# A recurrent step whose candidate is summed in the aggregate's PSUM bank, one step later

**Profile.** The page is one execution under the profiler, slowest core; times in us unless marked ns, Lnnn a source line. Parts: engine busy times, 40 slices in busy tenths (PEclk is TensorE's granted clock), DMA queues, the critical chain, the costliest instruction groups (busy, mean ns, idle before and its releaser), DMA issues.

```text
span 241.1 us, 5928 instructions; the slowest of 8 cores (238.3 to 241.1 us)
## 1 busy us (share of the span) xinstructions
PE 203.9 (85%) x2288; PEld 132.3 (55%) x2288; DVE 194.5 (81%) x577; ACT 144.9 (60%) x311; POOL 77.3 (32%) x81
## 2 busy tenths in 40 slices
PE   6398998888999777777877999968989999999960
PEld 1144543445444445556766566645556767876760
DVE  1698999999899986588799999775766779787873
ACT  4036555666655574579787876667645556655650
POOL 3113343433349581111212111059910020121252
PEclk9999999999999997999999999999999999999996
DMA  6970000000000000000000013311000000000112
GB/s 92 384 205 7 3 0 0 3 0 1 3 1 0 0 3 0 0 0 3 3 1 0 0 36 86 81 35 35 5 3 5 3 4 4 0 0 0 46 49 81
DMA packets 4251, 7.13 MB, mean 30 GB/s; under 512 B 640, under 2 KB 2432, under 8 KB 4096
## 3 DMA queue, kind: packets, MB, share of 16 engines
q1 hardware_dynamic: 4224, 6.76, 9.5%
HBM read 4.14 MB, written 1.05 MB: 22 GB/s over the span
## 4 chain that ended last, share of the span: by engine, by line
PE 44%; DVE 30%; ACT 9%; issue 9%; DMA 3%; POOL 3%; DVEq 1%; POOLq 0%
DVE norm_z L156 4%; PE bankG L1514 3%; PE bankF L1279 3%; DVE gru_rn L532 3%; DVE gru_split L489 3%; DVE gru_state L563 3%; DMA x_sb<-in_x 3%; ACT att_probs L762 3%; PE bankH L1514 2%; DVE gru_kept L558 2%; DVE norm_stats L121 2%; DVE gru_split L487 2%; PE bankH L1290 2%; PE bankC L166 2%; DVE gru_arg L536 2%
## 5 line engine op out<-in xcount | busy, mean ns | idle before, releaser
L145 POOL TENSOR_TENSOR norm_rstd<-norm_vareps,minus_half 128x4 f32<-128x4 f32 x16 | 17.0, 1060 | 56.6 <-DVE norm_vareps L131 56.6
L121 DVE BATCH_NORM_STATS2 norm_stats<-x_sb 128x6 f32<-128x128 f32 x64 | 13.9, 280 | 5.5 <-DMA x_sb<-in_x 5.2
L580 POOL TENSOR_TENSOR gru_zh<-gru_z,gru_state 128x512 f32<-128x512 f32 x8 | 10.2, 1270 | 20.9 <-ACT gru_z L460 20.9
L156 DVE TENSOR_SCALAR norm_z<-x_sb,norm_mv,norm_rstd 128x128 f32<-128x128 f32 x48 | 14.4, 363 | 0.7 <-POOL norm_rstd L145 0.6
L145 POOL TENSOR_TENSOR ffn_norm_rstd<-ffn_norm_vareps,minus_half 128x4 f32<-128x4 f32 x4 | 4.1, 1024 | 30.5 <-DVE ffn_norm_vareps L131 30.5
L1434 POOL TENSOR_TENSOR ffn_rstd<-ffn_vareps,minus_half 128x4 f32<-128x4 f32 (+1 forms) x5 | 4.9, 980 | 18.9 <-DVE ffn_vareps L1639 18.7
L580 POOL TENSOR_TENSOR gru_zh<-gru_z,gru_first 128x512 f32<-128x512 f32 x4 | 5.1, 1270 | 18.1 <-ACT gru_z L460 18.1
L457 ACT ACTIVATE gru_r<-bankD,b_rz 128x512 f32<-128x512 f32 x6 | 4.1, 688 | 10.5 <-PE bankD L368 10.5
L1514 PE MATMUL bankG<-pack,ffn_hidden 128*128 128x128 f32 x80 | 10.0, 280 | 0.5 <-ACT ffn_hidden L1547 0.5
L467 ACT ACTIVATE gru_n<-gru_arg,b_in 128x512 f32<-128x512 f32 x12 | 8.7, 722 | 2.8 <-DVE gru_arg L536 2.6
L1279 PE MATMUL bankF<-attn_probs,v 128*17 128x128 f32 x256 | 10.3, 276 | 0.0
(11 more groups left out here) (384 smaller groups left out, 777.6 us busy)
## 6 DMA issues: line engine op xcount, KB each, us to landing
pack<-in_pack SPq DMA_DIRECT2D x1, 1030.5 KB, 8.7
x_sb<-in_x SPq DMA_DIRECT2D x4, 256.0 KB, 9.3
adj<-in_adj SPq DMA_DIRECT2D x4, 256.0 KB, 9.4
attn_turned<-barred SPq DMA_DIRECT2D x8, 96.0 KB, 2.1
out<-ffn_xo SPq DMA_DIRECT2D x3, 256.0 KB, 2.4
wt_gru_pack<-in_gru_pack SPq DMA_DIRECT2D x1, 579.0 KB, 7.9
attn_turned<-barred SPq DMA_DIRECT2D x8, 64.0 KB, 2.7
row_pack<-in_row_pack SPq DMA_DIRECT2D x1, 384.0 KB, 10.5
```

The costliest lines, as they stand in the source:

```text
L121: nc.vector.bn_stats(norm.stats[i % 2][:, g, :], x[:, graph(g)])
L145: nc.gpsimd.tensor_tensor(norm.rstd[s][:], norm.vareps[s][:], w["minus_half"][:], ALU.pow).then_inc(norm.rstd_ready, 1)
L156: inst = nc.vector.tensor_scalar(z[:, graph(g)], x[:, graph(g)], norm.mv[s][:, g, 0:1], norm.rstd[s][:, g:g + 1], ALU.subtract, ALU.mult)
L580: nc.gpsimd.tensor_tensor(zh[s][:], z[s][:], h_of(k, s)[:], ALU.mult).then_inc(zh_ready, 1)
```

**Starting point.**

| what | us |
|---|---|
| time, median of 3 runs | 243.26 (242.63 to 243.4) |
| time of the profiled execution | 242.9 |
| its span, slowest core | 241.1 |
| r * (h_n + b) of step 0 starts | 20.14 |
| r * (h_n + b) of step 11 starts | 86.20 |
| last new state starts | 90.29 |
| one tanh (L467), mean | 0.722 |
| one product (1 - z) * n (L558), mean | 0.687 |
| busy share over the span: TensorE, VectorE, ScalarE, GpSimd | 85%, 81%, 60%, 32% |

**Computes.**

```python
A = (adj != 0)
for i in range(3):
    aggr = A^T @ (h @ weight[i])
    gi, gh = aggr @ w_ih.T + b_ih, h @ w_hh.T + b_hh
    r = sigmoid(i_r + h_r)
    z = sigmoid(i_z + h_z)
    n = tanh(i_n + r * h_n)
    h = (1.0 - z) * n + z * h
```

**Patch.** The product r * (h_n + b) is written into the PSUM bank of the aggregate once the aggregate has been split; the three candidate matmuls of step c are added onto it by TensorE in step c+1, behind that step's aggregation, and z's and n's state products come behind both. The sum on VectorE is gone, tanh reads and writes the bank, and (1 - z) * n is done as (z - 1) * n, subtracted from z * h, with GpSimd's 1 - z gone. The aggregation takes all high parts and then all low parts, each with its own wait, and the two banks for the transposes change places.

```diff
--- before.py
+++ after.py
@@ -301,18 +301,17 @@
     A = mk.sb("A", [P, GRAPHS, P], F16)
     first, state = sb2("first", [P, NB]), sb2("state", [P, NB])
     split, nodes, agg = (sb2(n, [P, 2, NB], F16) for n in ("split", "nodes", "agg"))
-    r, z, keep, n = (sb2(k, [P, NB]) for k in ("r", "z", "keep", "n"))
-    rn, arg, kept, zh = (sb2(k, [P, NB]) for k in ("rn", "arg", "kept", "zh"))
+    r, z, kept, zh = (sb2(k, [P, NB]) for k in ("r", "z", "kept", "zh"))
     agg_b, r_b = (banks["A"], banks["B"]), (banks["C"], banks["D"])
     z_b, hn_b = (banks["E"], banks["F"]), (banks["G"], banks["H"])
-    turn_b = [[b[s][:].bitcast(F16)[:, 0:NB] for b in (hn_b, z_b)] for s in range(STREAMS)]
+    turn_b = [[b[s][:].bitcast(F16)[:, 0:NB] for b in (z_b, hn_b)] for s in range(STREAMS)]
     x_in, adj_in = mk.per_set("x_in"), mk.per_set("adj_in")
     A_ready, first_ready = sem("A_ready"), sem("first_ready")
     hi_ready, lo_ready, nodes_mm, nodes_ready = (sem(k) for k in ("hi_ready", "lo_ready", "nodes_mm", "nodes_ready"))
     agg_mm, agg_hi_ready, agg_lo_ready = (sem(k) for k in ("agg_mm", "agg_hi_ready", "agg_lo_ready"))
     r_mm, z_mm, in_mm = sem("r_mm"), sem("z_mm"), sem("in_mm")
-    r_ready, z_ready, keep_ready, n_ready = (sem(k) for k in ("r_ready", "z_ready", "keep_ready", "n_ready"))
-    rn_done, arg_ready, kept_done, zh_ready = (sem(k) for k in ("rn_done", "arg_ready", "kept_done", "zh_ready"))
+    r_ready, z_ready, n_ready = (sem(k) for k in ("r_ready", "z_ready", "n_ready"))
+    rn_done, kept_done, zh_ready = (sem(k) for k in ("rn_done", "kept_done", "zh_ready"))
     state_ready, last_mm, x_ready = sem("state_ready"), sem("last_mm"), sem("x_ready")
     ALL = ((0, 0), (1, 0), (0, 1))
     ORDER = [(t, k, s) for t in range(TURNS) for k in range(STEPS) for s in range(STREAMS)]
@@ -363,11 +362,18 @@
                 inst = nc.tensor.transpose(agg_b[s][:, graph(g)], state[s][:, graph(g)], w["ident"][:])
             inst.then_inc(last_mm, 1)
 
-        def product(out, weight, gate, parts, which, start=False, stop=False):
+        def product(out, weight, gate, parts, which, start=False, stop=False, onto_vector=False):
             for j, (a, b) in enumerate(which):
                 inst = nc.tensor.matmul(out[:], weight[:, a, gate * P:(gate + 1) * P], parts[:, b, :],
-                                        start=start and j == 0, stop=stop and j == len(which) - 1)
+                                        start=start and j == 0, stop=stop and j == len(which) - 1,
+                                        skip_group_check=onto_vector)
             return inst
+
+        def candidate(c):
+
+            (_, k, s) = ORDER[c]
+            pe.wait_ge(rn_done, c + 1)
+            product(agg_b[s], w["Wc"][:, k], 2, agg[s], ALL, onto_vector=True).then_inc(in_mm, 1)
 
         def step(t, k, s):
             c = number(t, k, s)
@@ -390,12 +396,15 @@
                 after(pe, x_ready, (t - 1) * STREAMS + s + 1)
             if (t, k) == (0, 0):
                 pe.wait_ge(wt.gates_ready, (2, STEPS + 1)[s])
-            pe.wait_ge(nodes_ready, c + 1)
-            for g in range(G):
-                for part in range(2):
+            for part in range(2):
+                pe.wait_ge(nodes_ready, 2 * c + part + 1)
+                for g in range(G):
                     inst = nc.tensor.matmul(agg_b[s][:, graph(g)], nodes[s][:, part, graph(g)],
-                                            graphs_of(A, t * STREAMS + s)[:, g], start=part == 0, stop=part == 1)
+                                            graphs_of(A, t * STREAMS + s)[:, g],
+                                            start=part == 0 and g == 0, stop=part == 1 and g == G - 1)
             inst.then_inc(agg_mm, 1)
+            if c > 0:
+                candidate(c - 1)
             product(z_b[s], w["whh"], 1, split[s], ALL, start=True)
             product(hn_b[s], w["whh"], 2, split[s], ALL, start=True, stop=True)
             if folding:
@@ -409,7 +418,6 @@
             pe.wait_ge(agg_lo_ready, c + 1)
             product(r_b[s], w["Wc"][:, k], 0, agg[s], ALL[2:], stop=True).then_inc(r_mm, 1)
             product(z_b[s], w["Wc"][:, k], 1, agg[s], ALL[2:], stop=True).then_inc(z_mm, 1)
-            product(agg_b[s], w["Wc"][:, k], 2, agg[s], ALL, start=True, stop=True).then_inc(in_mm, 1)
             if (t, k, s) == (0, 0, 0):
                 pe.wait_ge(wt.gates_ready, 3)
                 wt.fold_gates(pe, range(2, STEPS))
@@ -426,6 +434,7 @@
                     to_nodes(t * STREAMS - 1)
                 if k == STEPS - 1 and s == 1:
                     to_nodes(t * STREAMS)
+            candidate(len(ORDER) - 1)
 
         parts = Parts()
         parts.run, parts.to_nodes, parts.to_features = run, to_nodes, to_features
@@ -441,8 +450,7 @@
         def take_nodes(t, k, s):
             for part in range(2):
                 act.wait_ge(nodes_mm, number(t, k, s) * 2 + part + 1)
-                inst = nc.scalar.activation(nodes[s][:, part, :], turn_b[s][part], ACT.Copy)
-            inst.then_inc(nodes_ready, 1)
+                nc.scalar.activation(nodes[s][:, part, :], turn_b[s][part], ACT.Copy).then_inc(nodes_ready, 1)
 
         def run(take_next):
             take_first(0)
@@ -463,8 +471,8 @@
                     take_nodes(*then)
                 else:
                     take_next()
-                act.wait_ge(arg_ready, c + 1)
-                nc.scalar.activation(n[s][:], arg[s][:], ACT.Tanh, bias=w["b_in"][:],
+                act.wait_ge(in_mm, c + 1)
+                nc.scalar.activation(agg_b[s][:], agg_b[s][:], ACT.Tanh, bias=w["b_in"][:],
                                      scale=1 / GATE_SCALE).then_inc(n_ready, 1)
                 if (k, s) == (STEPS - 1, 0) and t < TURNS - 1:
                     take_first((t + 1) * STREAMS)
@@ -529,11 +537,8 @@
                 c, then = number(t, k, s), following(t, k, s)
                 ahead = GRU + (t + 1) * STREAMS
                 dve.wait_ge(r_ready, c + 1)
-                nc.vector.scalar_tensor_tensor(out=rn[s][:], in0=hn_b[s][:], scalar=w["b_hn"][:], in1=r[s][:],
+                nc.vector.scalar_tensor_tensor(out=agg_b[s][:], in0=hn_b[s][:], scalar=w["b_hn"][:], in1=r[s][:],
                                                op0=ALU.add, op1=ALU.mult).then_inc(rn_done, 1)
-                dve.wait_ge(in_mm, c + 1)
-                dve.wait_ge(rn_done, c + 1)
-                nc.vector.tensor_tensor(arg[s][:], agg_b[s][:], rn[s][:], ALU.add).then_inc(arg_ready, 1)
                 if k == 0 and s == 0 and t > 0:
                     result(t * STREAMS - 1)
                 if k == STEPS - 1 and s == 1 and t < TURNS - 1:
@@ -554,13 +559,13 @@
                 if k == STEPS - 1 and t < TURNS - 1:
                     adjacency((t + 1) * STREAMS + s)
                 dve.wait_ge(n_ready, c + 1)
-                dve.wait_ge(keep_ready, c + 1)
-                nc.vector.tensor_tensor(kept[s][:], keep[s][:], n[s][:], ALU.mult).then_inc(kept_done, 1)
+                nc.vector.scalar_tensor_tensor(out=kept[s][:], in0=z[s][:], scalar=1.0, in1=agg_b[s][:],
+                                               op0=ALU.subtract, op1=ALU.mult).then_inc(kept_done, 1)
                 if then:
                     agg_low(*then)
                 dve.wait_ge(zh_ready, c + 1)
                 dve.wait_ge(kept_done, c + 1)
-                nc.vector.tensor_tensor(state[s][:], kept[s][:], zh[s][:], ALU.add).then_inc(state_ready, 1)
+                nc.vector.tensor_tensor(state[s][:], zh[s][:], kept[s][:], ALU.subtract).then_inc(state_ready, 1)
                 if k < STEPS - 1:
                     halve(t, k + 1, s)
                 elif t < TURNS - 1:
@@ -578,7 +583,6 @@
                 c = number(t, k, s)
                 pool.wait_ge(z_ready, c + 1)
                 nc.gpsimd.tensor_tensor(zh[s][:], z[s][:], h_of(k, s)[:], ALU.mult).then_inc(zh_ready, 1)
-                nc.gpsimd.tensor_scalar(keep[s][:], z[s][:], -1.0, 1.0, ALU.mult, ALU.add).then_inc(keep_ready, 1)
                 if (k, s) in ((1, 0), (2, 0)):
                     inverse_root(nc, pool, norm, w, GRU + (t + 1) * STREAMS + k - 1)
                 if c >= len(ORDER) - SETS:
```

**After the run.** The kernel now needs 0.74% more time.

The changed kernel takes 245.44 us (median of 6 runs, 245.0 to 246.17) against 243.31 us for the kernel before in the same comparison: a ratio of 1.0074 with a 95% interval of 1.0047 to 1.0101, slower by 2.1 us. Single executions with one die at a lower clock (up to 269 us) are left out of all ratios here.

What follows compares the result with a forecast made beforehand. VectorE set the pace of steps about 6.0 us each; the new chain through tanh makes them 6.04. Terms +0.4, +0.6 twice, +0.3 and -0.7 sum to +1.2, less GpSimd's little: about +0.9, 244.2 us, range 241.9 to 245.7.

Steps and rivals of the forecast that it cites:

- VectorE sets the pace where side work is long: Recurrent steps, 20 to 86 us: VectorE limits steps with much side work; without the sum they fall from 6.24 to 6.04 us.
- The chain of 6.04 us a step: Recurrent steps: tanh waits for the next step's nodes and aggregation; eleven steps at 6.04 make 66.4 us, +0.4.
- A short step: Step with little side work: rises from 5.54 to 6.04 us, since VectorE now waits for tanh.
- +0.6 each where the aggregation waits for weights or the residual: Steps 1 (weights) and 7 (residual): the candidate waits along with the aggregation, +0.6 us each.
- +0.3 for a later r: Last step: TensorE is the limit for r and has 0.65 us more ahead of it, partly hidden: +0.3 us.
- -0.7 for the missing sum: Behind the last step's r: VectorE's sum is gone ahead of the last normalise, -0.7 us.
- GpSimd's lighter load, "a little": GpSimd without 1 - z: takes a little off the +1.2 us sum, leaving about +0.9.
- The other side: Recurrent steps: TensorE's chain is shorter, VectorE stays the limit, 0.2 us saved in each of 11: 241.1 us; faster by over 0.3%: 0.22.

**Why the prediction was right, and where its sizes were off.**

The forecast was slower by about 0.9 us, at 244.2, with a range up to 245.7; measured was slower by 2.1, at 245.44, close to the upper end. The new chain was foreseen, and less than half of the loss.

**The main cause.** tanh of a step stands behind TensorE's work for the next step: r's state products, the aggregation and then the three products of the candidate. A recurrent step has become a closed chain of 6.00 us, of which TensorE holds 2.16, and where other work stands in TensorE's queue, or the aggregation waits, a step is longer still, up to 6.90. Six of the twelve steps grew by 0.39 to 1.15 us, more than the others gave back. With the three products put ahead of the aggregation and nothing else altered, an ordinary step is 5.56 us and the kernel takes 240.64 us; with them 0.65 us further back it is 6.65 us and the kernel takes 251.86.

**VectorE sets the pace where side work is long.** Right: those steps gained, 6.24 to 6.00 and 6.56 to 6.00 us. Between the first r * (h_n + b) and the last new state VectorE's busy time fell by 7.2 us, from 65.1 to 58.0, but it waited 12.7 us for tanh.

**The chain of 6.04 us a step.** Right, and the term that carries the forecast: 6.00 was measured. (z - 1) * n was to start 2.48 us after the copy of the low node part, and started 2.44 after it. The terms named for it (0.65 from that copy to the aggregation, 0.22 for its low matmuls, 0.81 for the candidate's, 0.76 for tanh) add up to 2.44, not 2.48, so the working was closer than its sum. A short step was to go from 5.54 to 6.04 and went to 6.00.

**+0.6 each where the aggregation waits for weights or the residual.** Right, and about right in size. These terms stood on top of a step of 6.04; the two steps took 6.90 and 6.43 us, 0.86 and 0.39 above that, together 1.25 against 1.2 forecast. Against the same steps before it is +0.45 and +0.44. The waits were listed incompletely, though: the step ahead of the residual's one has such a wait too, as said below.

**The last steps.** +0.3 for a later r and -0.7 for the missing sum were forecast. The path was as forecast, through TensorE to r, but nothing of the candidate's 0.65 us on it was hidden: the step from 10 to 11 went from 5.21 to 6.01 us. On top of the 6.04 that the sum had given this step too, that is nothing, and not +0.3. Behind it only 0.33 us came back, because the normalise in that place took 2.40 us instead of 1.92.

**What was mis-sized.** The sum put all eleven steps at 6.04 us and added 1.5 for three of them: 67.9 us from the first r * (h_n + b) to the last, where 68.86 was measured. Four steps came out above 6.04 without a term of their own: 6.14, 6.35, 6.72 and 6.30 us. The first two had taken nearly as long before (6.08 and 6.35).

The step from 4 to 5 took 6.72, +1.15 against the kernel before, and is the largest missing term. In it 0.45 us of transposes for the next set's norm stand on TensorE ahead of the candidate. Before, they delayed the aggregation alone, beside which tanh ran; now tanh stands behind them. With the transposes moved back alone the step was 6.28 us. The rest above 6.00 fits ScalarE's copy of the next set's first state, which stands between tanh and the aggregate's high part in both kernels (3.99 us from tanh to the next r * (h_n + b) before, 3.96 after), so it is a cost that the pattern of a quiet step leaves out and not one that the change made.

In the step from 5 to 6, of 6.30 us, the aggregation waits for the residual's sum (VectorE, 52.49 us, 0.68 long) and starts only at 53.27. The forecast had this wait for the next step alone. Taking one quiet step as the pattern, it did not walk the steps in which other work is issued in between.

**GpSimd's lighter load, "a little".** Undersized, if it is taken alone: with the candidate's products and VectorE's sum left as before and all the rest of the change made, the stretch from the first r * (h_n + b) to the last new state was 1.37 us shorter than before (68.78 against 70.15). Against that kernel, summing the candidate in TensorE's queue costs 3.8 us in the stretch. The kernel's time was 243.34 us, no different from before, though the mean over its cores was 0.7 us shorter. How much of this gain is left in the changed kernel, where VectorE waits for tanh in ten steps anyway, no run shows.

**The other side**, VectorE remaining the limit in every step, did not come about: VectorE waited for tanh in ten of the twelve steps.

**What to carry to other kernels.**

An operation taken off a busy engine by accumulating in PSUM isn't free: its result comes when TensorE's in-order queue reaches the products, so add up what the program puts ahead of them, and write the new chain as a closed loop (from one instruction to the same one a step later) beside the old limit. Put products whose result another engine waits for ahead of work that only the following step needs; here 0.45 us of place decided between 0.7% slower and 1% faster. And walk through the odd steps (first, last, change of set) one by one, since extra work issued there lands on the new chain.

**What the runs showed of the hardware.**

A VectorE instruction on 128 x 4 values took 0.17 us where no GpSimd instruction ran, 0.54 while GpSimd's 1 - z of 0.62 us ran, and in the changed kernel once 0.84, beside GpSimd's z * h; each time it ended with GpSimd's instruction. The rows of the changed kernel:

```profile
33.38 1.27 POOL L585 TENSOR_TENSOR gru_zh<-gru_z,gru_state 128x512 f32<-128x512 f32 x1 [5.33 <-ACT gru_z L468]
...
33.83 0.84 DVE L131 TENSOR_SCALAR norm_vareps<-norm_mv 128x4 f32<-128x4 f32 x1
```

GpSimd's is over at 34.65, VectorE's at 34.67. The Trainium skill, "SBUF — State Buffer", Who interferes with whom, calls the port pair shared by the two engines an exclusive lock: whichever issues first holds it for the whole instruction while the other blocks. For VectorE it names the two-port modes, which an instruction of this kind (TENSOR_SCALAR) can enter, and instructions with two inputs in SBUF. By that rule a short instruction that needs the pair can end no sooner than the one that holds it, and the times above agree with it. Not every VectorE instruction beside GpSimd was held: with all of the change but the move, a cast of 128 x 512 values took its usual 0.43 us (72.19 us on core 0) inside a GpSimd instruction of 2.08 us that had begun at 71.00.
